# A graph layer on one core: one-hots of 32 nodes per tile, three picked tiles of 32, and the node read moved

**Trace summary.** How to read it: one execution, slowest core, us unless ns; L and a number is a source line. 1 busy time by engine, 2 the same in 40 slices (tenths; PEclk the granted TensorE clock), 3 DMA queues, 4 the chain that set the end, 5 groups by cost and what they waited for, 6 DMA issues and landing times.

```text
span 3794.0 us, 91389 instructions
## 1 busy us (share of the span) xinstructions
PE 3539.9 (93%) x23509; PEld 1716.9 (45%) x23509; DVE 3138.1 (83%) x7867; ACT 2109.0 (56%) x7844; POOL 2801.0 (74%) x2935
## 2 busy tenths in 40 slices
PE   6999999999999999999999999999999999999997
PEld 3444444444444444444444444444444444444443
DVE  8888888888888888888888888888888888888887
ACT  5555555555555555555555555555555555555555
POOL 7777777777777777777777777777777777777772
PEclk9999999999999999999999999999999999999999
DMA  3111111111111111111111111111111111111111
GB/s 93 31 31 31 31 31 31 31 31 31 31 31 31 31 31 31 31 31 31 31 31 31 31 30 30 30 31 28 30 31 31 31 31 31 31 31 31 31 31 33
DMA packets 211480, 122.13 MB, mean 32 GB/s; under 512 B 135167, under 2 KB 185828, under 8 KB 211172
## 3 DMA queue, kind: packets, MB, share of 16 engines
q0 software_dynamic: 93792, 48.21, 9.6%
q1 hardware_dynamic: 117668, 73.69, 7.6%
HBM read 120.06 MB, written 1.60 MB: 32 GB/s over the span
## 4 chain that ended last, share of the span: by engine, by line
DVE 62%; issue 18%; DVEq 12%; PE 8%; DMA 0%; SPq 0%; ACT 0%; ACTq 0%
DVE prod L703 18%; DVE prod L713 11%; DVEq L789 9%; DVE win_sum L782 9%; DVE sum_s L720 6%; DVE inputs L698 5%; PE win_ps L410 4%; DVE v_sh L687 4%; PE pick_ps L424 3%; DVE picked_terms L746 3%; DVE acc L793 1%; DVE prod_s L692 1%; DVE prod L723 1%; DVEq L793 1%; DVE key_row L737 1%
## 5 line engine op out<-in xcount | busy, mean ns | idle before, releaser
L365 POOL DMA_INDIRECT rows<-x_rows_dram,src_slot x2931 | 2800.8, 956 | 934.4 <-issue 854.9
L537 ACT ACTIVATE inputs<-rows,sh_slot 128x32 f32<-128x32 f32 x3125 | 744.1, 309 | 1003.7 <-DVE rows L751 702.0
L410 PE MATMUL win_ps<-prod,onehot 128*64 128x360 f32 x6250 | 1120.9, 480 | 4.8 <-issue 3.1
L544 ACT ACTIVATE dist<-cst,neg_local 128x64 f32<-128x64 f32 x3125 | 822.5, 337 | 0.0
L398 PE MATMUL w_ps<-w_sb,hidden 64*128 64x256 f32 x6250 | 805.8, 377 | 1.6 <-ACT hidden L525 1.5
L703 DVE TENSOR_TENSOR prod<-w_ps,inputs 128x768 f32<-128x768 f32 x782 | 740.5, 947 | 0.0
L525 ACT ACTIVATE hidden<-hid_ps,b_sb 128x256 f32<-128x256 f32 x782 | 361.0, 462 | 659.0 <-PE hid_ps L383 657.4
L398 PEld LDWEIGHTS w_ps<-w_sb,hidden 64*128 64x128 f32 x6250 | 604.1, 190 | 63.0 <-ACT hidden L525 2.9
L410 PEld LDWEIGHTS win_ps<-prod,onehot 128*64 128x64 f32 x6250 | 380.0, 136 | 532.7 <-issue 529.6
L793 DVE TENSOR_TENSOR acc<-acc,win_ps 40x64 f32 x782 | 171.5, 219 | 514.6 <-issue 453.1
L424 PE MATMUL pick_ps<-x_high,masks 128*128 128x384 bf16 (+1 forms) x1552 | 547.0, 352 | 0.4
(11 more groups left out here) (66 smaller groups left out, 1817.9 us busy)
## 6 DMA issues: line engine op xcount, KB each, us to landing
feat_slot<-feat_dram SPq DMA_DIRECT2D x196, 256.0 KB
rows<-x_rows_dram,src_slot POOLq DMA_INDIRECT x2931, 2.4
sh_slot<-sh_dram SPq DMA_DIRECT2D x196, 32.0 KB
node_slot<-pick_keys_dram SPq DMA_DIRECT2D x194, 32.0 KB
src_slot<-src_dram SPq DMA_DIRECT2D x196, 8.0 KB
y_sb<-x_table_dram SPq DMA_DIRECT2D x1, 1664.0 KB, 10.4
dst_sb<-dst_dram SPq DMA_DIRECT2D x1, 1568.0 KB, 6.4
acc<-x_cols_dram SPq DMA_DIRECT2D x1, 1200.0 KB
```

The source lines that it names most:

```text
L365: pool.indirect_dma_start(out=rows[:, u, t, :], out_offset=None, in_=x_rows, in_offset=bass.IndirectOffsetOnAxis(ap=src_slot[u // LOAD][:, ...
L410: mm = pe.matmul(to, hot[:, t, :], terms[:, t, :, :, :], start=t < 2, stop=t + 2 >= n)
L537: op = act.activation(inputs[u % 2][:, t, 0:ROW], rows[:, u, t, :], ACT.Copy, scale=sh_slot[u // LOAD][:, u % LOAD, t, 0:1])
L544: op = act.activation(dist[:, t, :], iota, ACT.Abs, bias=neg_local[:, bass.ds((UNROLL * i + u) * TILES + t, 1)])
```

**Old kernel.**

| | before |
|---|---|
| time, median of 3 | 3796.35 us |
| the profiled execution, its span | 3795.77 us, 3794.0 us |
| PE busy | 3539.9 us (93%) |
| DVE busy | 3138.1 us (83%) |
| POOL busy | 2801.0 us (74%) |
| ACT busy | 2109.0 us (56%) |
| gathers by GpSimd | 2931, the first at 3.5 us, the last at 3734.7 us |
| POOL from 1000 to 2000 us | 786 instructions |
| DVE product of 768 columns, L703 | 947 ns |
| DVE sum_window, L782 | 524 ns |
| PE matmul of a pick, L424 | 348 to 352 ns, a new one starts each 0.18 us |
| accumulates seen at | 2001.26, 2005.56, 2009.64, 2013.98 us |
| DVE key_row, masks, picked_terms, rows of a pick | 0.18, 0.69, 0.58, 0.59 us |
| chain that ended last | DVE 62%, issue 18%, DVEq 12%, PE 8% |

**Computes.**

```python
h = relu(edge_feat @ W1 + b1)
w = (h @ W2 + b2).reshape(e, 4, 8, 8)
s_e, v_e = s[src], v[src]                        # gathers of the source node
m0 = ALPHA * (einsum('ei,eio->eo', s_e * sh0, w_000) + C110 * einsum('eim,em,eio->eo', v_e, sh1, w_110))
m1 = ALPHA * (einsum('ei,em,eio->eom', s_e, sh1, w_011) + einsum('eim,eio->eom', v_e * sh0, w_101))
out0 = segment_sum(m0, dst) + SI_SCALE * (s @ si_w0)
out1 = segment_sum(m1, dst) + SI_SCALE * einsum('nim,io->nom', v, si_w1)
y = layernorm(x + concatenate([out0, out1]))
```

**Patch.** A tile's one-hot now gives the node's distance from the first node of the tile, and is 32 wide, so each of the four tiles has its own group of 32 PSUM lanes in the scatter. A second one-hot of 64 columns a batch, in the same tensor, says for each lane where it falls from the first node of the batch; `turn_window` uses it in place of a constant. The scatter's matmul reads the products as they lie, and `sum_window` reads PSUM with a stride instead. Three batches of eight have a picked tile (6, 9 and 11, counted from the start of a step), their masks are built in halves at other batches, and multiply and sum of a pick are in different batches; the table has its columns in another order, so the pick's matmul reads and writes without a stride. The read of the first node stands ahead of `sum_window`, behind the product of 768 columns. The checks ahead of the loop, the first loads, `find_highs` and the first split of the table changed to suit.

```diff
+NEAR = P // TILES
+MARKS = TILES * NEAR + WINDOW
-PICK_STEPS = 4
+PICK_AT = (6, 9, 11)
+PICKS = len(PICK_AT)
+PICK_STEPS = {1: (0, 0, 3), 2: (0, 3, 5), 3: (0, 5, 8), 4: (1, 0, 2), 5: (1, 2, 6), 6: (1, 6, 8),
+              7: (2, 0, 5), 0: (2, 5, 8)}
...
                 for t in range(n):
-                    at = t % 2 * HALF
-                    to = win_ps[at:at + HALF, u % 2, 0:PRODS].rearrange("n (b o i) -> n b i o", b=BLOCKS, o=MUL)
-                    mm = pe.matmul(to, hot[:, t, :], terms[:, t, :, :, :], start=t < 2, stop=t + 2 >= n)
+                    at = t * NEAR
+                    mm = pe.matmul(win_ps[at:at + NEAR, u % 2, 0:PRODS], hot[:, at:at + NEAR],
+                                   terms[:, t, :, :, :].rearrange("e b i o -> e (b i o)"), start=True, stop=True)
                 mm.then_inc(scattered, 1)
...
                 pe.matmul(win_ps[at:at + SUMS, u % 2, TURN_COL:TURN_COL + WINDOW], win_sum[u % 2][0:k, :],
-                          cst[0:k, C_PAIR:C_PAIR + WINDOW], start=True, stop=True).then_inc(win_turned, 1)
+                          onehot[u % 2][0:k, TILES * NEAR:MARKS], start=True, stop=True).then_inc(win_turned, 1)
...
             def distances(i, u, n):
                 at_least(act, onehot_ready, UNROLL * i + u)
                 for t in range(n):
-                    op = act.activation(dist[:, t, :], iota, ACT.Abs,
-                                        bias=neg_local[:, bass.ds((UNROLL * i + u) * TILES + t, 1)])
-                op.then_inc(dist_done, 1)
+                    act.activation(dist[:, t * NEAR:(t + 1) * NEAR], cst[:, C_NEAR:C_NEAR + NEAR], ACT.Abs,
+                                   bias=neg_local[:, bass.ds((UNROLL * i + u) * TILES + t, 1)])
+                act.activation(dist[:, TILES * NEAR:MARKS], cst[:, C_FAR:C_FAR + WINDOW], ACT.Abs,
+                               bias=neg_place[:, bass.ds(UNROLL * i + u, 1)]).then_inc(dist_done, 1)
...
-                at_least(act, scattered, UNROLL * i + u - 1)
-                act.activation(onehot[u % 2][:, 0:n, :], dist[:, 0:n, :], ACT.Relu,
+                at_least(act, win_turned, UNROLL * i + u - 1)
+                act.activation(onehot[u % 2][:, :], dist[:, :], ACT.Relu,
...
-                dve.tensor_reduce(win_sum[u % 2][0:k, :],
-                                  win_ps[0:k, u % 2, 0:PRODS].rearrange("n (s i) -> n s i", i=TERMS), AX_X,
+                dve.tensor_reduce(win_sum[u % 2][0:k, :].rearrange("n (b o) -> n b o", b=BLOCKS),
+                                  win_ps[0:k, u % 2, 0:PRODS].rearrange("n (b i o) -> n b o i", b=BLOCKS, i=TERMS), AX_X,
                                   ALU.add).then_inc(win_summed, 1)
...
-            def accumulate(i, u):
+            def first_node(i, u):
+
+                return dve.value_load(first_sb[0:1, bass.ds((UNROLL * i + u) * TILES, 1)], min_val=0, max_val=n_nodes - 1)
+
+            def accumulate(i, u, node):
 
                 g, at = UNROLL * i + u, u % 2 * HALF
-                node = dve.value_load(first_sb[0:1, bass.ds(g, 1)], min_val=0, max_val=n_nodes - 1)
...
                         def between():
-                            if before and not slow:
-                                sum_window(i, u - 1, TILES)
+                            if not before or slow:
+                                return None
+                            node = first_node(i, u - 1)
+                            sum_window(i, u - 1, TILES)
+                            return node
...
             def picks_before(i, u, first, last):
+                if u == 0 and not first:
+                    sum_pick(i, PICKS * i - 1, 1)
+                if u == 1 and not first:
+                    multiply_pick(PICKS * i)
                 if u == 2 and not first:
-                    select(i, 2 * i, 3, UNROLL * i - 4)
-                if u == 6:
-                    select(i, 2 * i + 1, 7, UNROLL * i)
+                    sum_pick(i, PICKS * i, 3)
+                if u == 4 and not last:
+                    multiply_pick(PICKS * i + 1)
+                if u == 5 and not last:
+                    sum_pick(i, PICKS * i + 1, 6)
+                if u == 7:
+                    multiply_pick(PICKS * i + 2)
```

More of the change, by code:

```diff
@@ L57 @@
 KEYS = LOWS * P
-PICK_STEPS = 4
+PICK_AT = (6, 9, 11)
+PICKS = len(PICK_AT)
+PICKED_BATCHES = tuple(sorted(b % UNROLL for b in PICK_AT))
+PICK_STEPS = {1: (0, 0, 3), 2: (0, 3, 5), 3: (0, 5, 8), 4: (1, 0, 2), 5: (1, 2, 6), 6: (1, 6, 8),
+              7: (2, 0, 5), 0: (2, 5, 8)}
 PIECES = 3
-C_EYE, C_IOTA, C_PAIR, C_FOLD, C_PIECE, C_ALL = 0, 128, 192, 256, 288, 291
+C_EYE, C_NEAR, C_FAR, C_FOLD, C_PIECE, C_LANE, C_ALL = 0, 128, 160, 224, 256, 259, 260
+MID_NEAR, MID_FAR = (NEAR - 1) / 2, (WINDOW - 1) / 2
+CHECKS = 4
 def at_least(eng, sem, value):
@@ L84, in build @@
     highs = high_consts.shape[1]
-    picks = 2 * (n_iters - 1)
-    assert UNROLL == 8 and LOAD <= tail < UNROLL and pick_src.shape[1] == picks
+    picks = PICKS * (n_iters - 1)
+    assert UNROLL == 8 and LOAD <= tail <= PICK_AT[0] and pick_src.shape[1] == picks
+    assert pick_keys.shape[1] == (picks + 1) * P
     assert highs * ROW <= 512 and highs == -(-n_nodes // KEYS) and n_nodes < 1 << 15
@@ L134, in build @@
         is_high = sb("is_high", [P, picks, highs], BF16)
-        node_slot = [sb(f"node_slot{s}", [P, P], I16) for s in range(2)]
+        node_slot = [sb(f"node_slot{j}", [P, P], I16) for j in range(PICKS)]
         key_row = sb("key_row", [P, P], I16)
-        masks = [sb(f"masks{s}", [P, LOWS, P], BF16) for s in range(2)]
+        masks = [sb(f"masks{j}", [P, LOWS, P], BF16) for j in range(PICKS)]
         picked_terms = sb("picked_terms", [P, ROW, highs])
@@ L145, in build @@
         prod = [sb(f"prod{s}", [P, TILES, BLOCKS, TERMS, MUL]) for s in range(2)]
-        dist = sb("dist", [P, TILES, WINDOW])
-        onehot = [sb(f"onehot{s}", [P, TILES, WINDOW]) for s in range(2)]
+        dist = sb("dist", [P, MARKS])
+        onehot = [sb(f"onehot{s}", [P, MARKS]) for s in range(2)]
         edge_sum = sb("edge_sum", [P, TILES, SUMS])
@@ L178, in build @@
         highs_found = sem("highs_found")
-        nodes_in = [sem(f"nodes_in{s}") for s in range(2)]
+        nodes_in = [sem(f"nodes_in{j}") for j in range(PICKS)]
         keys_found = sem("keys_found")
@@ L242, in tiles, with is_picked @@
             return tail_tiles if last and u == tail - 1 else TILES
+        def is_picked(i, u):
+            return u in PICKED_BATCHES and (u == PICK_AT[0] or not isinstance(i, int) or i > 0)
         def landed(i, u, n):
-            return {3: 48 * i + 64, 7: 48 * i + 48}.get(u, 64 * i + 16 * n)
+            if u not in PICKED_BATCHES:
+                return 64 * i + 16 * n
+            return 48 * i + (48 if u == PICK_AT[0] else 64)
         def pick_for(i, u):
-            return 2 * i + 1 if u == 7 else 2 * i
+            return PICKS * i + {6: 1, 1: -1, 3: 0}[u]
         def by_dma(i, u, last):
-            return tiles(u, last) - (u == 7 or u == 3 and (not isinstance(i, int) or i > 0))
+            return tiles(u, last) - is_picked(i, u)
         def lanes(n):
-            return P if n > 1 else HALF
+            return NEAR * n
         banks = [w_ps[s][:, 2 * h:2 * h + 2, :].rearrange("p t c -> p (t c)") for s in range(2) for h in range(2)]
@@ L290, in _, with load_nodes_of @@
                 sp.dma_start(to, what).then_inc(picks_in, 16)
[L292 to L297, removed]
+            def load_nodes_of(k, j):
+                sp.dma_start(node_slot[j][:, :], pick_keys[:, bass.ds((k - 1) * P, P)].broadcast_to([P, P])
+                             ).then_inc(nodes_in[j], 16)
+            load_nodes_of(1, 0)
             def load_nodes():
@@ L314, in step @@
                     load_nodes()
-                load_nodes_of(2 * i + 2, 0)
-                for u in (3, 0, 1, 2):
+                load_nodes_of(PICKS * i + 2, 1)
+                load_nodes_of(PICKS * i + 3, 2)
+                for u in (3, 1, 0, 2):
                     sp.wait_ge(gathered[u], landed(i, u, TILES))
@@ L320, in step @@
                 load_edges(2 * i + 2, 0)
-                if more:
-                    load_nodes_of(2 * i + 3, 1)
+                load_nodes_of(PICKS * i + 4, 0)
                 if more or tail > LOAD:
-                    for u in (7, 4, 5, 6):
+                    for u in (6, 4, 5, 7):
                         sp.wait_ge(gathered[u], landed(i, u, TILES))
@@ L418, in pick @@
                     pe.wait_ge(masks_built, k)
-                lows = LOWS // PICK_STEPS
-                for low in range(part * lows, (part + 1) * lows):
+                for low in range(low_0, low_1):
                     some = -(-(n_nodes - low * P) // KEYS)
-                    to = pick_ps[:, 0:ROW * highs].rearrange("e (c h) -> e c h", h=highs)[:, :, 0:some]
                     for q, table in enumerate((x_high, x_mid, x_low)):
```

(112 more changed lines are left out.)

75 lines of the change are left out of this document (34 added, 41 removed).

**Forecast.** GpSimd's 29 gathers, 36.2 us a step, were taken as the bound, VectorE just under; with stalls 36.5 us. 98 x 1.7 = 167 us less and about 5 us more at the start gave 3632 us, 8 in 10 between 3590 and 3685.

**After the run.** The kernel now needs 3.4% less time.

The changed kernel takes 3667.91 us (median of 4 runs, 3666.69 to 3668.07), the kernel before, timed beside it, 3796.28 us: a ratio of 0.9662, 95% interval 0.9645 to 0.9679, or 128 us less.

A forecast was written before the change was run, and what follows sets the result against it.

The forecast's parts named there:

- The sum: Whole kernel: 98 steps at 1.7 us less, 167 us, plus about 5 us at the start, giving 3632 us.
- GpSimd was said never to rest: GpSimd's gathers in the kernel before: no rest between them, 1.247 us each, 37.4 us a step.
- The read would hide behind the product: VectorE's node read: hidden behind the 0.95 us product, 0.29 us of addressing staying; 0.53 us a batch, 4.2 us a step.
- The scatter's eight matmuls would take some 0.88 us: TensorE's scatter of four tiles at once: like the fold, 0.88 us for 1.43; 0.55 us a batch, 4.4 a step.
- TensorE would need about 34 us a step: TensorE: from about 35.5 us a step, scatter gives 4.4 us, the pick's 24 extra matmuls cost about 3 net.
- VectorE would need 35.5 us: VectorE: from 37.6 us a step, 4.2 us less by the read, about 2.1 us back for the third pick.
- So it becomes the bound: GpSimd, with 29 gathers a step at 36.2 us, sets the pace, VectorE just under; with stalls 36.5 us a step.
- stalls as large as today's: Whole kernel: if stalls stay as large as in the kernel before, the time is 3670 us.
- the floor of 3585: GpSimd's lower limit for the kernel: 2834 gathers take 3535 us, plus some 45, about 3585 us.
- The start would cost 5 us more: Start of the kernel: longer first loads and checks add about 5 us.
- The strongest way to a slower kernel: VectorE's queue still held by the hoisted read: 39.6 us a step, about 3930 us; slower overall given 0.04.

**Why the prediction was right in its direction and range, and 36 us too low.**

The kernel went from 3796.28 to 3667.91 us; 3632 was forecast, with 3590 to 3685 as the range.

The main cause of the gain: VectorE read each batch's first node into a register right ahead of the accumulate and stood idle for it while it was the engine that set the pace: 0.66 us a time in 688 of the 782 batches, 453.1 us in all. Moved ahead of the window sum, behind a product of 0.95 us, the read runs while VectorE's datapath is busy. With that move alone the kernel took 3740.96 us, ratio 0.9846, which is 58 us of the 128; with that move alone undone the changed kernel took 3975.55 us, 308 us more. The move alone stops there because GpSimd's 30 gathers a step then set the pace, at 37.5 us in the profiled execution of 3720.11 us; why the other executions of that kernel took 3741 is not known. The third pick, a tile whose source rows TensorE and VectorE take from a table in SBUF so that GpSimd need not gather them, takes one gather off each step: with two picks the changed kernel took 3717.95 us, some 50 us more than with three. The scatter (the matmuls that sum the products by node) in four groups of 32 lanes makes the room on TensorE that the third pick fills: alone on the kernel before it brought 0.1%, but with the scatter in two groups of 64 again the changed kernel took 3905.02 us. So the effects of the three don't add; each is worth what the next slowest engine leaves.

Point by point:

- The sum took 1.7 us off each of 98 steps of eight batches. It starts from the span of 3794.0 us; from the time of 3796.35 it gives 3635 and not 3632.
- GpSimd was said never to rest in the kernel before, with 1.247 us a gather. That is a misreading: its gathers start 1.273 us apart on average there (2931 from 3.5 to 3734.7 us), as ahead of 177 of them it waited 79.5 us in all for the other engines or for its indices; the 854.9 us of idle time in that sum belong to the other 2754 gathers, not to all. The floor is nearly right all the same: the two kernels with 30 gathers a step in which GpSimd does set the pace take 37.5 us a step, 1.25 us a gather.
- The read would hide behind the product: right in what it gave. It was sized at 0.53 us a batch; the accumulate now starts 0.18 us after the start of the product before it, where it started 0.92 us after, so 0.74 us went where nothing else was waited for. The addressing, which was kept in the sum at 0.29 us, is hidden too for the most part. Only the last part of the register work runs under the long product itself; VectorE's queue begins it 0.29 us earlier, under the instructions ahead of that product.
- The scatter's eight matmuls would take some 0.88 us, as those of the final fold do, which already ran in four groups with 400 columns: right, 0.81 us for 360 columns in place of 1.43. The Trainium skill, page "TensorEngine Tiling (Array Packing)", section Tiling Modes, lists two tiles for 128x64 and four for 128x32, which work in parallel; by that, the trace agrees, as 0.81 is little more than half of 1.43. That page's section Theoretical Speedup gives up to 2x for 64 columns and up to 4x for 32, so up to 2x from one to the other, an estimate; the measured gain is 1.43 / 0.81 = 1.8.
- TensorE would need about 34 us a step: right. A step of 36.8 us, less the 274.0 us it waits for the window sum over 98 steps (2.8 a step), is 34.0.
- VectorE would need 35.5 us: mis-sized, as the read was. A step of 36.8 us less its waits for TensorE, (147.8 + 98.8) / 98 = 2.5, is about 34.
- "So it becomes the bound", said of GpSimd at 36.2 us a step with VectorE just under it: this is the step that failed. TensorE is 56% of the chain that ended last and GpSimd none. Neither TensorE nor VectorE has 36.2 us of work; they wait for each other, about 2.8 and 2.5 us a step. TensorE can't turn a window before VectorE has summed it in the middle of the next batch's products; what stands behind the turn, up to 15 pick matmuls of 0.16 to 0.18 us, then makes VectorE wait for the pick or the next turn. The prediction allowed 0.3 us a step for all stalls, and the step is 0.6 above GpSimd's 36.2. With the third piece left out of each pick, 24 matmuls a step fewer, the kernel took 3616.57 us and the chain was GpSimd's, at 36.5 us a step; so about half of the 0.6 is the ring's, and the rest is there even when GpSimd sets the pace. The time of 3668 came out at what the prediction named for stalls as large as today's, 3670, but it wasn't forecast that they would be.
- Of the 36 us, the step is 0.3 x 98 = 29 (1.4 us less where 1.7 was forecast), the start of the sum at the span about 2, and the start of the kernel about 2.
- The end was put at 45 us after the gathers in the floor of 3585; it is 56.5, because GpSimd isn't the bound and the backlog of its lead is worked off last. This doesn't explain the 36 us: the sum subtracts from the whole time of the kernel before, whose end was 59.3 us (3794.0 - 3734.7).
- The start would cost 5 us more: nearly right. The third batch's messages begin at 53.7 us, where they began at 48.5, but the ninth batch's last product begins 7.4 us later (85.90 and 78.51 us). The first batch's begin 12 us later, of which a part is work that stood inside the loop before.
- The strongest way to a slower kernel, a read that isn't hidden, was priced at 3930 us. It did not come about; with the read put back right ahead of the accumulate the changed kernel took 3975.55, so the price was a little low.

What stays open: with one piece less, when GpSimd does set the pace, a step takes 36.5 us and not 29 x 1.25 = 36.25. Most gathers there take 0.94 us, but 178 of the 2834 take more than 1 us (1.16 and 1.17 us for the two between 2000 and 2040 us). Of these, 164 ran at the same time as VectorE's building of a pick's masks, which only 583 of all gathers did. That the masks are the cause isn't shown by a run. Nor was another order of turn and picks on TensorE tried. The change also put the table's columns in another order and spread the picks' work over more batches, and no run takes either back alone; from the starts of the pick's matmuls of 384 columns, 0.163 us apart where they were 0.185, the new order is worth an estimated 54 x 0.022 = 1.2 us of TensorE a step.

**What to carry to other kernels.**

When several engines are nearly level, price a change by the next slowest engine's step, and then take two of the level engines and follow one batch through both: if each waits for the other inside a batch, the step is longer than the work of either (here 36.8 us against 34). An engine's gain that is worth nothing today (here the scatter, 0.1%) can be what lets a later change pay (here 6%). A register read for an address belongs behind the longest instruction ahead of its use, and whoever runs ahead of a slower consumer leaves a backlog that is paid after its own last instruction.

**What the runs showed of the hardware.**

- A register read from SBUF on VectorE's queue, with the register work around it, takes 0.67 us: from 2002.88 to 2003.55 in the changed kernel, with 0.30 and 0.19 us for its two longest pieces in the kernel before. It costs nothing where 0.95 us of product and the instructions ahead of it keep the datapath busy, and 0.66 us of idle time in front of an instruction that needs its value at once. The queue began it 0.29 us before the product that stands ahead of it in the program.
- TensorE's four groups of 32 output lanes run side by side with fp32 data of 128 rows: eight matmuls of 360 columns in 0.81 us against 1.43 in two groups of 64. The records give each of them 479 ns in one case and 480 in the other, so the mean of one matmul hides the gain; the span of the group shows it.
- VectorE's sum of 128x360 numbers in PSUM to 128x40 takes 522 ns on average with a stride in what it reads and 524 ns without.
- The pick's matmuls of 384 columns start 0.163 us apart in the changed kernel, where they read and write without a stride, and 0.185 us apart in the kernel before, with one; those of 416 columns start 0.176 us apart in both.
- GpSimd's indirect gathers of 128 rows start 1.25 us apart where nothing holds them: 0.94 us of work and 0.30 us to the next.
